# Four graph layers on one core: order of jobs in the attention sums, unrolled node products, other shares of zero stores and gate moves

**Profiler page.** The page is one execution under the profiler, slowest core; times in us unless marked ns, Lnnn a source line. Parts: engine busy times, 40 slices in busy tenths (PEclk is TensorE's granted clock), DMA queues, the critical chain, the costliest instruction groups (busy, mean ns, idle before and its releaser), DMA issues. The chain is left out here.

```text
span 6668.1 us, 149829 instructions
## 1 busy us (share of the span) xinstructions
PE 4859.2 (73%) x58935; PEld 3380.5 (51%) x58935; DVE 3907.1 (59%) x4081; ACT 2088.3 (31%) x5585; POOL 3167.6 (48%) x2864
## 2 busy tenths in 40 slices
PE   1556777775879668888477877749896997577765
PEld 1444666665434334444277767634443543366664
DVE  6778988888110366666687667940002002588887
ACT  0222236775000068888565445620000000000000
POOL 0000008885647167750166555727563663166664
PEclk8667988887889689999777777869996988587787
DMA  5996446775979466655143333419994986255553
GB/s 172 316 312 220 165 146 262 279 285 226 328 258 365 138 218 226 229 215 184 71 185 149 137 136 137 176 61 364 329 338 166 363 321 223 84 190 190 189 185 127
DMA packets 538289, 1444.34 MB, mean 217 GB/s; under 512 B 83014, under 2 KB 400648, under 8 KB 477576
## 3 DMA queue, kind: packets, MB, share of 16 engines
q1 hardware_dynamic: 445322, 1283.50, 53.8%
q0 software_dynamic: 65856, 102.87, 4.6%
q10 hardware_dynamic: 26656, 51.39, 2.1%
HBM read 1084.81 MB, written 352.74 MB: 216 GB/s over the span
## 5 line engine op out<-in xcount | busy, mean ns | idle before, releaser
L210 POOL DMA_INDIRECT gate_b<-mv_rows,mv_idx x1568 | 1768.4, 1128 | 520.0 <-issue 478.1
L1405 PE MATMUL ps_h<-ring,h 128*128 128x512 bf16 (+1 forms) x4116 | 863.3, 363 | 182.5 <-DMA ring<-adjT_s 147.4
L3019 POOL TENSOR_TENSOR g_msg<-g_msg 128x455 f32<-128x455 f32 x343 | 599.1, 1752 | 394.0 <-DVE g_msg L2867 394.0
L1405 PEld LDWEIGHTS ps_h<-ring,h 128*128 128x128 bf16 x4116 | 387.8, 100 | 625.3 <-issue 264.3
L2989 ACT ACTIVATE g_msg<-g_psg,g_expw 128x64 f32<-128x64 f32 x2401 | 533.1, 349 | 469.5 <-PE g_psg L2942 437.3
L3286 POOL TENSOR_TENSOR q_msg<-q_msg 128x448 f32<-128x448 f32 x343 | 478.8, 1401 | 322.2 <-DVE q_msg L3195 322.2
L1455 DVE COPY high<-ps_h 128x512 f32<-128x512 f32 x42 | 29.1, 692 | 996.7 <-PE ps_l L1410 996.7
L1444 ACT COPY low<-ps_l 128x448 f32<-128x448 f32 x42 | 22.4, 532 | 1597.8 <-PE ps_l L1410 1597.8
L1410 PE MATMUL ps_l<-ring,h 128*64 128x448 bf16 x4116 | 445.7, 356 | 0.0
L840 POOL IOTA f_spare_i<- 128x8 int32 x1 | 0.1, 134 | 915.7 <-POOLq L106 915.7
L2867 DVE TENSOR_TENSOR g_msg<-g_msg 128x455 f32<-128x455 f32 x343 | 356.9, 1051 | 106.4 <-ACT g_msg L2992 105.7
(11 more groups left out here) (389 smaller groups left out, 10603.4 us busy)
## 6 DMA issues: line engine op xcount, KB each, us to landing
ring<-adjT_s SPq DMA_DIRECT2D x196, 1568.0 KB
ring<-adj_s SPq DMA_DIRECT2D x98, 1568.0 KB
adj_s<-m_strip SPq DMA_DIRECT2D x49, 1568.0 KB
adjT_s<-m_strip SPq DMA_DIRECT2D x49, 1568.0 KB
g_rows<-sloc_d SPq DMA_DIRECT2D x49, 1568.0 KB, 7.5
g_rowd<-dloc_d SPq DMA_DIRECT2D x49, 1568.0 KB, 6.7
q_rows<-sloc_d SPq DMA_DIRECT2D x49, 1568.0 KB, 6.6
q_gates<-gate_b SPq DMA_DIRECT2D x343, 224.0 KB, 2.7
```

Of the source, the lines that this page charges most:

```text
L210: nc.gpsimd.indirect_dma_start(gate_b, bass.IndirectOffsetOnAxis(ap=mv_idx[:, b, k:k + 1], axis=0), mv_rows[:, b, k * D:(k + 1) * D], None ...
L1405: nc.tensor.matmul(sums(ps_h[:, bank, h], h), h3[:, k, 0:P], moving(t, h), start=k == 0, stop=k == NT - 1)
L3019: nc.gpsimd.tensor_tensor(msg[:, b, 2, :], msg[:, b, 1, :], upper(b, 1), ALU.subtract).then_inc(last, 1)
```

**Starting point.**

| what | value |
|---|---|
| time, median of 3 runs | 6662.7 us (6661.4 to 6663.5) |
| the profiled execution: its own time / its span | 6669.7 / 6668.1 us |
| busy over the span: TensorE, VectorE, ScalarE, GpSimd | 4859.2, 3907.1, 2088.3, 3167.6 us |
| ranking, 200 to 300 us: VectorE busy; transfer engines; rate | 80.0 us; 1.02; 315 GB/s |
| ranking: first and last scan of the 26 parts start at | 119.2 and 581.2 us |
| later part of the sort, 700 to 1000 us: VectorE busy; transfer engines | 266.3 us; 0.44 |
| attention stage, 2450 to 3310 us: TensorE, ScalarE, GpSimd busy; transfer engines | 720.9, 715.9, 395.4 us; 0.52 |
| attention sums, 3337 to 4375 us: TensorE, VectorE, ScalarE, GpSimd busy; granted clock | 807.9, 799.4, 564.4, 652.6 us; 0.78 |
| node products, one block of seven: layer 1, layer 2 (twice), layer 3 | 11.67, 7.91, 14.36 us |

**Task.**

```python
# layer 1: attention over the edges of a receiver
edges  = sent @ We_k + We_b
s_att  = edges @ Ws_k + Ws_b
r_att  = recv @ Wr_k + Wr_b
logits = mish(s_att + r_att) @ Wa_k + Wa_b
unnorm = exp(logits - segment_max(logits, receivers)[receivers])
weights = unnorm / segment_sum(unnorm, receivers)[receivers]
out_nodes = segment_sum(weights * edges, receivers)
# layer 2, twice: two mean aggregations and a product of the node itself
x @ w_self + b_self + 0.5 * (agg_in @ w_s2d + b_s2d) + 0.5 * (agg_out @ w_d2s + b_d2s)
# layer 3: node and edge MLPs, then messages
x_t = leaky_relu(x @ W1n + b1n) @ W2n + b2n
e_t = leaky_relu(edge_attr @ W1e + b1e) @ W2e + b2e
msgs = x_t[src] * e_t * dp_scale
```

**Patch.** Zero stores: one instead of two per part of the ranking, two instead of one per pair of the sort, and six instead of two behind it. Gate moves: 15 turns instead of 11 beside the attention stage, four instead of five beside each of the last four sweeps. Node products: loops unrolled, `hT` and the transposed PSUM tile in two buffers, the transposes of block i+1 ahead of the product of block i, read from the table without a copy, results copied from PSUM into the tables without a staging tile; the stores to DRAM go to the branch for long segments, which these inputs do not take. Attention sums: picks of destinations in unit 1 and maxima in unit 2 of VectorE (were 2 and 1), picks of sources in unit 4 and shift in unit 5 (were 5 and 4); on TensorE `ends_of` behind gather 1 (was 0) and `spread_of` in unit 5 (was 3); the exponential in unit 6 (was 5); `logits` kept with the destination block first.

```diff
-MOVES = {... "attend": (18, 29), "sweep2": (29, 34), "sweep3": (34, 39), "sweep4": (39, 44), "sweep5": (44, 49)}
+MOVES = {... "attend": (18, 33), "sweep2": (33, 37), "sweep3": (37, 41), "sweep4": (41, 45), "sweep5": (45, 49)}
...
-                        for z in range(2):
-                            zero(sp, zero_gate, (i * 4 + (2 * b + z)) * ZW)
+                        zero(sp, zero_gate, (i * 2 + b) * ZW)
...
                     turn(i, False)
-                    zero(sp, zero_gate, (i + (gate_done - 1)) * ZW)
+                    for z in range(2):
+                        zero(sp, zero_gate, (i * 2 + (gate_done - 2 + z)) * ZW)
...
# node_product, TensorE
-                    def turn(i, first):
-                        pe.wait_ge(copied, i + 1)
-                        pe.nop(nofuse=True)
+                    def turn(i):
+                        if i >= 2:
+                            pe.wait_ge(moved, 2 * (i - 1))
                         for j in range(NB):
-                            tr = nc.tensor.transpose(ps_x[:, j // 4, ...], hst[:, j, :], ident[:])
+                            tr = nc.tensor.transpose(ps_x[:, i % 2, j // 4, ...], h_sb[:, i * NB + j, :], ident[:])
                         tr.then_inc(turned, 1)
-                        pe.wait_ge(moved, i * 2 + 2)
-                        pe.wait_ge(prep, 2)
+
+                    def product(i):
+                        pe.wait_ge(moved, 2 * (i + 1))
...
-                    turn(0, True)
-                    with pe.Fori(1, NBLK) as i:
-                        turn(i, False)
+                    for i in range(NBLK):
+                        if i + 1 < NBLK:
+                            turn(i + 1)
+                        product(i)
...
# node_product, VectorE
-                        nc.vector.tensor_copy(hst[:], h_sb[:, nodes, :]).then_inc(copied, 1)
...
-                        for b in range(banks):
-                            w = min(per_bank, NB - b * per_bank)
-                            ct.did(nc.vector.tensor_copy(
-                                stage[:, b * per_bank:b * per_bank + w, :],
-                                ps_m[:, b, 0:w * width].rearrange("p (j f) -> p j f", j=w)))
-                        ct.wait()
...
-                        for cols, keep_in in local:
-                            nc.vector.tensor_copy(keep_in[:, nodes, :], stage[:, :, cols]).then_inc(sw_chain, 1)
+                        for n, table in enumerate(into):
+                            for kept, rows in pieces(n, table, i):
...
+                                    last = nc.vector.tensor_copy(kept, rows)
+                        last.then_inc(taken, 1)
...
# l1_peaks, ScalarE
-                        nc.scalar.copy(logits[:, lo * NT:hi * NT], ps[:, k, 0:(hi - lo) * NT]).then_inc(copied, 1)
+                        by_block = logits[:].rearrange("p (d s) -> p s d", s=NT)[:, lo:hi, :]
+                        nc.scalar.copy(by_block, ps[:, k, 0:(hi - lo) * NT].rearrange("p (s d) -> p s d", d=NT)).then_inc(copied, 1)
...
# l1_gather, VectorE
                                 if u == 1:
+                                    pick_d(i, J + 1)
+                                if u == 2:
                                     peaks_of(i, J + 1)
-                                if u == 2:
-                                    pick_d(i, J + 1)
                                 if u == 4:
+                                    pick_s(i, J + 1)
+                                if u == 5:
                                     shift_of(i, J + 1)
-                                if u == 5:
-                                    pick_s(i, J + 1)
...
# l1_gather, TensorE
-                            if u == 0 and more:
+                            if u == 1 and more:
                                 ends_of(i, J + 1)
...
-                            if u == 3 and more:
+                            if u == 5 and more:
                                 spread_of(i, J + 1)
...
# l1_gather, ScalarE
-                            if u == 5 and more:
+                            if u == 6 and more:
                                 expo(i, J + 1)
```

More of the change, by code:

```diff
@@ L51 @@
 ZW = 2048
-MOVES = {"build": (0, 8), "sweep0": (8, 13), "sweep1": (13, 18), "attend": (18, 29), "sweep2": (29, 34), "sweep3": (34, 39),
-         "sweep4": (39, 44), "sweep5": (44, 49)}
+MOVES = {"build": (0, 8), "sweep0": (8, 13), "sweep1": (13, 18), "attend": (18, 33), "sweep2": (33, 37), "sweep3": (37, 41),
+         "sweep4": (41, 45), "sweep5": (45, 49)}
 assert SG * 2 * GE == EP and SG - SG_RANK <= NT - 1
@@ L676, in turn @@
                         gate_load(sp, gates, i * 2 + b, b, i * 2 + (SG_RANK + b), first)
-                gate_done = 2 * NCH
+                gate_done = NCH
                 turn(0, True)
@@ L680, in _ @@
                     turn(i, False)
-                    zero(sp, zero_gate, (i + (gate_done - 1)) * ZW)
-                rest = range((gate_done + PAIRS - 1) * ZW, ZG, ZW)
+                    for z in range(2):
+                        zero(sp, zero_gate, (i * 2 + (gate_done - 2 + z)) * ZW)
+                rest = range((gate_done + 2 * (PAIRS - 1)) * ZW, ZG, ZW)
                 for at in rest:
                     zero(sp, zero_gate, at, min(ZW, ZG - at))
-                sp.wait_ge(zr, 16 * (gate_done + PAIRS - 1 + len(rest)))
+                sp.wait_ge(zr, 16 * (gate_done + 2 * (PAIRS - 1) + len(rest)))
             @block.vector
@@ L1603, in build_program, with node_product @@
     bias_phase("0b", ["L0_gnn_b2"], close0)
-    def node_product(tag, width, fill, local=(), stores=(), hidden=False, prepare=None):
+    def node_product(tag, fill, into, hidden=False, prepare=None):
+        width = D * len(into)
         per_bank = min(NB, 512 // width)
@@ L1616, in sb @@
                 return c.enter_context(nc.sbuf_tensor(name + tag, shape, dt))
[L1617 to L1622, removed]
+            wcat = sb("wcat", [D + 1, P if hidden else width])
+            hT = sb("hT", [D + 1, 2, BW])
+            ps_x = c.enter_context(nc.psum_tensor("ps_x" + tag, [D, 2, 2, 512], F32))
             ps_m = c.enter_context(nc.psum_tensor("ps_m" + tag, [P, banks, 512], F32))
@@ L1630, in node_product, with pieces @@
                 ps_hid = c.enter_context(nc.psum_tensor("ps_hid" + tag, [P, 2, 512], F32))
-            copied, turned, moved, made, taken, stored, wl = (
-                sem(f"{n}{tag}") for n in ("np_copied", "np_turned", "np_moved", "np_made", "np_taken", "np_stored", "np_w"))
+            turned, moved, made, taken, wl = (
+                sem(f"{n}{tag}") for n in ("np_turned", "np_moved", "np_made", "np_taken", "np_w"))
             hid_made, hid_out, hid_act, prep, chain = (
                 sem(f"{n}{tag}") for n in ("np_hid", "np_hidout", "np_hidact", "np_prep", "np_chain"))
-            extra = prepare(c) if prepare else None
+            extra = prepare(c, ps_m) if prepare else None
             loads = [0]
+            def pieces(n, table, i):
+                col = n * D
+                full = NB // per_bank
+                if full:
+                    rows = ps_m[:, 0:full, 0:per_bank * width].rearrange("p b (j f) -> p b j f", f=width)[:, :, :, col:col + D]
+                    yield table[:, i * NB:i * NB + full * per_bank, :].rearrange("p (b j) d -> p b j d", j=per_bank), rows
+                rest = NB - full * per_bank
+                if rest:
+                    rows = ps_m[:, full, 0:rest * width].rearrange("p (j f) -> p j f", f=width)[:, :, col:col + D]
+                    yield table[:, i * NB + full * per_bank:(i + 1) * NB, :], rows
             with nc.Block() as block:
@@ L1645, in _ @@
                         loads[0] += 48
[L1647 to L1655, removed]
                 @block.tensor
                 def _(pe):
-                    pe.wait_ge(wl, loads[0])
-                    if extra is not None:
-                        extra["pe"](pe, prep)
-                    def turn(i, first):
-                        pe.wait_ge(copied, i + 1)
-                        pe.nop(nofuse=True)
+                    def turn(i):
+                        if i >= 2:
+                            pe.wait_ge(moved, 2 * (i - 1))
                         for j in range(NB):
-                            tr = nc.tensor.transpose(ps_x[:, j // 4, (j % 4) * P:(j % 4 + 1) * P], hst[:, j, :], ident[:])
+                            tr = nc.tensor.transpose(ps_x[:, i % 2, j // 4, (j % 4) * P:(j % 4 + 1) * P], h_sb[:, i * NB + j, :], ident[:])
                         tr.then_inc(turned, 1)
-                        pe.wait_ge(moved, i * 2 + 2)
-                        pe.wait_ge(prep, 2)
+                    def product(i):
+                        pe.wait_ge(moved, 2 * (i + 1))
                         if hidden:
@@ L1673, in turn @@
                                 mm = nc.tensor.matmul(ps_hid[:, half, 0:SPLIT[half]], wcat[:],
```

(97 more changed lines are left out.)

**Outcome.** Run time went down by 3.1%.

The changed kernel takes 6453.5 us (median of four runs, 6445.4 to 6466.3) against 6662.4 us before (four runs, 6661.4 to 6663.5), a ratio of 0.9687 with a 95% interval of 0.9672 to 0.9701. The profiled execution took 6449.8 us, with a span of 6448.2 us.

A forecast was written before the change was run, and what follows sets the result against it. Transfer engines bound the ranking, TensorE's idle waits the attention sums, a serial chain the node products: 6662.7 - 60 + 3 - 85 - 92 - 10 = 6418.7, with shortfall 6430 us, between 6365 and 6510.

The forecast's parts named there:

- the 60 us of the ranking: Ranking: transfer engines bind at about 312 GB/s; one zero store less takes a part from 18.5 to 16.2 us, 60 us less.
- the 10 us of the gate moves: Gate moves taken out of four sweeps, the attention stage having room on GpSimd: 10 us less.
- the 11 us set aside for shortfall: Whole kernel: some shortfall raises the summed 6418.7 us to the forecast 6430 us.
- The sort: Sort: it takes the zero stores moved out of the ranking at half-used transfer engines, 3 us more.
- The attention sums: Attention sums: TensorE's waits for source picks (71.1 us) and one-hot buffers (near 100) nearly go; half of 171 counted, -85 us.
- The node products: Node products: serial chain shortened by transposes a block ahead and one PSUM copy; 97 us less, 92 taken.
- the 5 us set aside for first visits to straight-line code: Node products: allowance for first visits to straight-line code, lowering the 97 us gain to 92.
- The way to a slower kernel that was named: Attention sums: VectorE waits some 5 us for destination rows in 49 blocks, 245 us; other gains halve, 6700 us; slower 0.03.

**Why the prediction was right in its time, and where its steps missed.**

**The total.** 6430 us was forecast, in a range of 6365 to 6510; 6453.5 us was measured. The medians differ by 209 us, the two profiled executions by 219.9. Of these, the new order of jobs in the attention sums brought 91.7 us and the unrolled node products 34.7 + 33.4 us in layers 1 and 3; layer 2 as a whole fell by 43.7 us, its two products by 7 x 2 x 3.5 = 49 us by their blocks; the attention stage fell by 14.0. That the total came out inside the range is in part luck: the 60 us of the ranking and the 10 us of the gate moves did not come, and products that gained some 26 us more than counted, 7 us more in the sums, 14 us that nobody had forecast and the 11 us set aside for shortfall made up for most of it.

**The ranking (forecast 60 us less, measured 0.6).** The step that failed reads a full share of the transfer engines, 1.02 at 315 GB/s, as a bound, beside a TensorE wait of 59.5 us for gate inputs. That wait was misread: it is a single one ahead of the first gate (59.5 us before, 59.0 after, 59.8 even in the kernel whose ranking was 86 us shorter), and none for gate inputs returns in the 26 parts. Half the zero stores took the rate to 249 GB/s and the share to 0.87, and no wait of TensorE or VectorE changed by more than half a microsecond. What bound was a chain between engines: VectorE compares, then waits about 3.4 us for ScalarE's scaled gates (91.6 us in all before, 91.3 after), whose products TensorE began only behind the last bend of the part before. With the first bend of a part moved behind the scan, one line, that wait was gone, VectorE was busy 98%, the ranking ended 86 us sooner and the kernel took 6369.1 us (one run). With it moved and the zero stores back at two per part, the transfers ran at 375 GB/s with a share of 1.03, the ranking ended 16.6 us later than with one store, and the kernel took 6372.7 us (one run). So a share near one stood at 315 and at 375 GB/s alike: it did not tell how much more could pass. The Trainium skill, in "Perfetto Trace Analysis", section "Identifying the Most-Contended Engine", says of the transfer engines to go by throughput against the memory's peak "instead of occupancy (since 16 DMA engines make occupancy misleading)". These runs agree that the share misleads; the memory's peak was not measured.

**The sort (forecast 3 us more, measured 1.8).** It took the stores at 228 GB/s and 0.60 of the engines, and VectorE had 346 us of work in the stage's 388, before and after.

**The attention sums (forecast 85 us less, measured 91.7).** The size was near, the mechanism only in part right. The forecast saw two idle times of TensorE, 71 us for the source picks and about 100 us for the one-hot tables, and counted half of both; the half was a guess that came near by luck. The order of jobs (on VectorE the maxima and the shift one unit later and the picks one unit earlier, on TensorE the matmuls for both later) is the cause of all of it: with the old order in the changed kernel the stage went back to 1030.6 us and the kernel to 6539.3 us. But the two do not add up. With only the maxima back in their old place the picks' wait was still gone, and the stage took 1023.6 us: TensorE then waited 101 us in the scatters, for GpSimd, where it had been 23 with the old order. What counted was the place of the maxima, worth 84 us: behind a gather VectorE, which takes its jobs in order, stood and waited for the maxima's 49 matmuls (114 us, longest 5.6), with the remainders of the next unit behind that wait, and through them GpSimd and the scatters. Now the pick of destinations and one more remainder lie between the start of those matmuls and the job that needs them, and that wait is 32 us. It fell by 82 us between the kernels with the maxima early and late. Two things stay open: whether the late maxima would bring it all without the earlier source picks, and how much of it goes with TensorE's clock, granted at 0.80 in the stage with the maxima late and 0.75 with them early.

**The node products (forecast 97 us by blocks, 92 counted; measured about 118).** The blocks were sized at 7.5, 5.1 and 10.2 us and measured at 6.9, 4.4 and 10.0, and the 5 us set aside for first visits to straight-line code, which rested on no row, were not needed. The reason was partly different: with each block's transposes put back behind the product before it, the blocks took 7.4, 5.8 and 11.4 us, so the look-ahead gives 33 of 113 us. The rest is what is left by subtraction, the serial chain with fewer links: no copy in front of the transposes, no staging copy behind the product, no loop turn. Which of these gives how much was not tried.

**The gate moves (forecast 10 us less).** No effect was measured: with the old shares the kernel took 6461.9 us and had the same ratio to before. Layer 2 took 1178.8 us with them and 1193.3 in the changed kernel, but that is not the moves: among kernels with the new shares and the same node products two more took 1188.6 and 1192.7 us, and two took 1172.7 and 1178.0. TensorE's granted clock in the 57 us from the first product on was 0.58 to 0.60 in the three long ones, and 0.85 in the three short ones, the one with the old shares included. What sets it was not tried.

**The attention stage (not forecast, 14 us less).** It is 842.0 us before and 827 to 831 us in all seven kernels with the new node products, whatever the moves, the order, the zero stores. The cause is open. Before, TensorE shows 17 us of idle times that nothing in the profile releases, six of them of 2.2 to 3.3 us. They are no sufficient cause: the kernel with the late bend and two zero stores per part has 14 us of them and took 828.2 us, the one with the old shares of moves shows none and took 827.2.

**The way to a slower kernel that was named** was a VectorE that waits some 5 us in each of the 49 blocks for the destination row. It does wait, 25 us in all instead of 1, about a tenth of the 245 us of that scenario: the row is asked for later and needed sooner, and the copy takes 6.9 us.

**What to carry to other kernels.**

Before counting on relief of a transfer queue, look for an engine whose wait for transfers returns in each turn of the chain, and read how often a wait occurs beside its sum: the 59.5 us here were one wait. A share of 1.02 or 1.03 stood beside 315 and 375 GB/s alike. With in-order engines, put between the issue of another engine's work and the job that needs it enough work of one's own. Sums of waits do not tell which engine binds, as with unchanged work every engine's idle time falls by what the stage gains; moving one job and looking at which single wait moves with the stage does. When one wait is taken away, check that it did not reappear one link further, as the picks' 71 us did in the scatters (23 to 101 us).

**What the hardware showed that was not expected.**

GpSimd's subtraction on 128 x 455 elements takes 0.94 us beside a few small jobs of VectorE and 2.46 us beside one of its wide ones, in the same stage (over the stage 0.94 to 2.56 us, median 2.32):

```profile
3702.36 0.94 POOL L3013 TENSOR_TENSOR g_msg<-g_msg 128x455 f32<-128x455 f32 x1 [0.64 <-DVE g_msg L2861]
...
3704.06 2.46 POOL L3013 TENSOR_TENSOR g_msg<-g_msg 128x455 f32<-128x455 f32 x1 [0.75 <-DVE g_msg L2861]
```

The long one lies beside a one-hot comparison of 1.88 us that VectorE began 0.2 us earlier. The Trainium skill, in "SBUF — State Buffer", section "SBUF: two separate sides", tells of a port pair that these two engines lock against each other for a whole instruction, among other cases when VectorE's reads two inputs from SBUF, as this comparison does. The rows agree with that, and no run here isolates it.

The shift's subtraction on VectorE kept its time (mean 0.83 us before and after) though it now reads the logits without a stride, while the ScalarE copies that write them with one take 1.03 us instead of 0.57.
